# Relative-position bias of an attention layer: rows made in an earlier stage, four heads per accumulator, one transpose per four heads, no loops

### What is the reference?

```python
attn = softmax(einsum('bhsd,bhtd->bhst', q, k) * scale)
rel_idx = jnp.arange(S)[:, None] - jnp.arange(S)[None, :] + (S - 1)
rel_bias = bias_table[rel_idx].transpose(2, 0, 1)
attn = attn + rel_bias[None]
out = jnp.einsum('bhst,bhtd->bhsd', attn, v)
```

### What does the change do?

The table is now loaded, turned, reduced by its last row and stored to G by a class `BiasRows`, beside the layernorm `n2` ahead of the first layer's routed attention, far earlier. The reversed values are kept in the order key tile, head, batch, column, so that a head's weights are read in place, without a copy to a slot. Four heads share an accumulator: each has 32 partitions, and its four key tiles are accumulated there. One transpose per 128 queries then turns four heads at once, and VectorE adds four heads with one instruction per batch. The Hankel tiles are loaded in sets of four, with two sets of buffers, so the third set waits for the first group's products. All loops are unrolled.

```diff
+class BiasRows:
+    def __init__(self, st, K, table, G, stored):
+        self.K, self.table, self.G, self.stored, self.R = K, table, G, stored, table.shape[0]
+        self.tb, self.gt, self.last = st.sb("table", [P, 4, NH]), st.sb("rows", [NH, S]), st.sb("last", [NH, 1])
+        self.pt = st.ps("table_turned", [NH, N])
...
+    def on_sync(self, sp):
+        full = self.R // P * P
+        sp.dma_start(self.tb[:, 0:full // P, :], self.table[0:full, :].rearrange("(t p) h -> p t h", p=P)).then_inc(self.loaded, 16)
+        sp.dma_start(self.tb[0:self.R - full, full // P, :], self.table[full:self.R, :]).then_inc(self.loaded, 16)
+        sp.wait_ge(self.padded, 1)
+        sp.wait_ge(self.filled, 1)
+        sp.dma_start(self.G, self.gt[:]).then_inc(self.stored, 16)
+        sp.wait_ge(self.stored, 16)
+
+    def on_tensor(self, pe):
+        pe.wait_ge(self.loaded, 32)
+        for t in range(self.R // P + 1):
+            n = min(P, self.R - t * P)
+            last = pe.transpose(self.pt[:, t * P:t * P + n], self.tb[0:n, t, :], self.K.ident[0:n, 0:n])
+        last.then_inc(self.turned, 1)
+
+    def on_scalar(self, act):
+        R = self.R
+        act.wait_ge(self.turned, 1)
+        act.mul(self.last[:], self.pt[:, R - 1:R], -1.0).then_inc(self.negated, 1)
+        act.wait_ge(self.negated, 1)
+        act.activation(self.gt[:, 0:R], self.pt[:, 0:R], ACT.Identity, bias=self.last[:, 0:1]).then_inc(self.filled, 1)
+
+    def on_gpsimd(self, pool):
+        pool.memset(self.gt[:, self.R:S], 0.0).then_inc(self.padded, 1)
...
+    HQ = 4
...
-        vr = st.sb("vr", [P, B, KT, D])
-        slot, hk = st.sb("slot", [P, 2, KT, B, HD]), st.sb("hankel", [P, 2, HW])
+        vr, hk = st.sb("vr", [P, KT, NH, B, HD]), st.sb("hankel", [P, 2 * HQ, HW])
...
                 sp.wait_ge(stored, 16)
+                for i in range(NH // HQ):
+                    if i >= 2:
+                        sp.wait_ge(od, i - 1)
+                    for j in range(HQ):
+                        src = bass.AP(G.tensor, (i * HQ + j) * S, [[1, P], [1, HW]])
+                        sp.dma_start(hk[:, i % 2 * HQ + j, :], src).then_inc(hl[i % 2], 16)
+                    if i == 0:
+                        sp.dma_start(crow[:], row(table[R - 1, :])).then_inc(loaded, 16)
...
+                pe.wait_ge(made, 2)
+                for k in range(KT):
+                    if k >= 2:
+                        pe.wait_ge(copied, k - 1)
+                    for b in range(B):
+                        last = pe.matmul(ps_r[:, k % 2, b, :], flip[:], V[:, b * TB + KT + k, :], start=True, stop=True)
                     last.then_inc(rev, 1)
...
+                def products(i):
+                    if i == 0:
+                        pe.wait_ge(copied, KT)
+                    elif i >= 2:
+                        pe.wait_ge(oc, i - 1)
+                    pe.wait_ge(hl[i % 2], 16 * HQ * (i // 2 + 1))
                     for k in range(KT):
-                        last = pe.matmul(ps_o[32 * k:32 * k + 32, j, :], slot[:, j, k, :, :].rearrange("p b d -> p (b d)"),
-                                         hk[:, j, (KT - 1 - k) * P:(KT - 1 - k) * P + N], start=True, stop=True)
+                        for j in range(HQ):
+                            at = (KT - 1 - k) * P
+                            last = pe.matmul(ps_o[32 * j:32 * j + 32, i % 2, :],
+                                             vr[:, k, i * HQ + j, :, :].rearrange("p b d -> p (b d)"),
+                                             hk[:, i % 2 * HQ + j, at:at + N], start=k == 0, stop=k == KT - 1,
+                                             skip_group_check=True)
                     last.then_inc(od, 1)
 
+                def finals(i):
+                    pe.wait_ge(oc, i + 1)
+                    if i >= 2:
+                        pe.wait_ge(yd, i - 1)
                     for t in range(KT):
-                        last = pe.matmul(ps_f[:, j, t * B * HD:(t + 1) * B * HD], ot[:, j, t * P:(t + 1) * P],
-                                         sel[:], start=True, stop=True)
+                        last = pe.transpose(ps_f[:, i % 2, t * P:(t + 1) * P], ot[:, i % 2, t * P:(t + 1) * P], K.ident[:])
                     last.then_inc(fd, 1)
 
+                for i in range(NH // HQ):
+                    products(i)
+                    if i:
+                        finals(i - 1)
+                finals(NH // HQ - 1)
...
+                for i in range(NH // HQ):
+                    dve.wait_ge(fd, i + 1)
+                    f = ps_f[:, i % 2, :].rearrange("p (t j b d) -> p t j b d", t=KT, j=HQ, b=B)
+                    for b in range(B):
+                        y = Y[:, b * TB:b * TB + KT, i * HQ * HD:(i + 1) * HQ * HD].rearrange("p t (j d) -> p t j d", j=HQ)
+                        last = dve.tensor_tensor(y, y, f[:, :, :, b, :], ALU.add)
+                    last.then_inc(yd, 1)
...
-        layernorm(nc, K, "n2", K.X, K.XN, K.XNT)
+        bias_stored = nc.alloc_semaphore("bias_rows_stored")
+        layernorm(nc, K, "n2", K.X, K.XN, K.XNT,
+                  beside=lambda st: BiasRows(st, K, a["L1_attn_bias_table"], G, bias_stored))
```

More of the change, by code:

```diff
@@ L195, in _ @@
                     fetch(sp)
+                if side is not None:
+                    side.on_sync(sp)
                 if gamma is not None:
@@ L264, in __init__ @@
         self.copied, self.merged = st.sem("w_copied"), st.sem("w_merged")
+    def on_sync(self, sp):
+        return
     def on_tensor(self, pe):
@@ L1910, in routed_attention, with on_sync, relative_bias @@
     project(nc, K, "m0_out", K.XNasT, A * WD, a["L0_ffn_Wo"], a["L0_ffn_bo"], turned=True)
-def relative_bias(nc, K, V, table, Y, G):
+class BiasRows:
[3 more added lines that the diff above has]
+        self.pt = st.ps("table_turned", [NH, N])
+        self.loaded, self.turned = st.sem("table_loaded"), st.sem("table_turned")
+        self.padded, self.filled, self.negated = st.sem("rows_padded"), st.sem("rows_filled"), st.sem("last_negated")
+    def on_sync(self, sp):
+        full = self.R // P * P
[19 more added lines that the diff above has]
+        pool.memset(self.gt[:, self.R:S], 0.0).then_inc(self.padded, 1)
+def relative_bias(nc, K, V, table, Y, G, stored):
     R = table.shape[0]
@@ L1923, in relative_bias @@
     KT = N // P
-    U = 2 * N
     HW = N + (KT - 1) * P
+    HQ = 4
     with Stage(nc, "bias") as st:
-        tb, gt = st.sb("table", [P, R // P + 1, NH]), st.sb("gt", [NH, U])
-        crow = st.sb("crow", [P, NH])
-        flip, sel = st.sb("flip", [P, P]), st.sb("sel", [P, 32])
-        vr = st.sb("vr", [P, B, KT, D])
-        slot, hk = st.sb("slot", [P, 2, KT, B, HD]), st.sb("hankel", [P, 2, HW])
[L1932 to L1937, removed]
+        crow, cs = st.sb("crow", [P, NH]), st.sb("cs", [P, B, D])
+        vr, hk = st.sb("vr", [P, KT, NH, B, HD]), st.sb("hankel", [P, 2 * HQ, HW])
+        ot, flip = st.sb("ot", [P, 2, N]), st.sb("flip", [P, P])
+        ps_r = st.ps("rev", [P, 2, 2, D])
+        ps_s, ps_o, ps_f = st.ps("sum", [P, B, D]), st.ps("o", [P, 2, N]), st.ps("f", [P, 2, N])
+        loaded, made, rev, copied, sums, chain = (st.sem(x) for x in ("loaded", "made", "rev", "copied", "sums", "chain"))
         hl = [st.sem(f"hankel{j}") for j in range(2)]
-        vs, od, oc, fd, yd = (st.sem(x) for x in ("vslot", "o", "ocopied", "final", "y"))
+        od, oc, fd, yd = (st.sem(x) for x in ("o", "ocopied", "final", "y"))
         with st.block() as block:
@@ L1942, in _ @@
             def _(sp):
[L1943 to L1948, removed]
-                sp.wait_ge(stored, 16)
[L1951 to L1960, removed]
+                sp.wait_ge(stored, 16)
+                for i in range(NH // HQ):
[6 more added lines that the diff above has]
+                        sp.dma_start(crow[:], row(table[R - 1, :])).then_inc(loaded, 16)
             @block.gpsimd
@@ L1964, in _ @@
                 pool.memset(flip[:], 0.0).then_inc(made, 1)
-                pool.memset(sel[:], 0.0).then_inc(made, 1)
-                pool.wait_ge(made, 2)
+                pool.wait_ge(made, 1)
                 pool.affine_select(out=flip[:], in_=flip[:], compare_op=ALU.not_equal, fill=1.0, base=-(P - 1),
                                    pattern=[[1, P]], channel_multiplier=1).then_inc(made, 1)
[L1969 to L1985, removed]
             @block.tensor
             def _(pe):
[L1989 to L1993, removed]
                 for b in range(B):
@@ L1997, in _ @@
                 last.then_inc(sums, 1)
[L1998 to L2004, removed]
-                    last.then_inc(rev, 1)
[L2007 to L2011, removed]
-                    for k in range(KT):
-                        last = pe.matmul(ps_o[32 * k:32 * k + 32, j, :], slot[:, j, k, :, :].rearrange("p b d -> p (b d)"),
-                                         hk[:, j, (KT - 1 - k) * P:(KT - 1 - k) * P + N], start=True, stop=True)
```

(22 more changed lines are left out.)

### Where does the old version spend its time?

How to read it: one execution, slowest core, us unless ns; L and a number is a source line. 1 busy time by engine, 2 the same in 40 slices (tenths; PEclk the granted TensorE clock), 3 DMA queues, 4 the chain that set the end, 5 groups by cost and what they waited for, 6 DMA issues and landing times. The chain is left out here.

```text
span 2887.4 us, 37973 instructions
## 1 busy us (share of the span) xinstructions
PE 2051.4 (71%) x13661; PEld 1045.7 (36%) x13661; DVE 1699.3 (59%) x3151; ACT 994.9 (34%) x1732; POOL 934.1 (32%) x1098
## 2 busy tenths in 40 slices
PE   7698878775689871999998824444839593348992
PEld 4233335224322350222222412331414273247991
DVE  4766635674378642788886157996683505445442
ACT  3467752330034330677667202110110211134330
POOL 2122211350234404576553111232361101342325
PEclk9789978897889985899999656555869796579996
DMA  5100000000100014001100220000101100342113
GB/s 178 42 23 21 21 13 19 1 2 13 21 1 1 6 45 174 23 27 30 34 27 8 85 81 8 2 2 15 60 29 40 35 0 5 109 161 85 52 45 98
DMA packets 82081, 118.57 MB, mean 41 GB/s; under 512 B 18981, under 2 KB 58929, under 8 KB 80881
## 3 DMA queue, kind: packets, MB, share of 16 engines
q1 hardware_dynamic: 73313, 104.29, 11.2%
q0 software_dynamic: 3664, 9.32, 1.1%
q10 hardware_dynamic: 4928, 2.62, 0.3%
HBM read 78.65 MB, written 37.29 MB: 40 GB/s over the span
## 5 line engine op out<-in xcount | busy, mean ns | idle before, releaser
L1234 DVE TENSOR_REDUCE a_mx<-a_SM 128x2 f32<-128x1024 f32 x256 | 300.6, 1217 | 66.6 <-PE a_SM L1116 66.6
L1217 ACT ACTIVATE a_P<-a_ST 128x512 f32<-128x512 f32 x512 | 280.5, 594 | 120.1 <-PE a_ST L1142 120.0
L924 ACT ACTIVATE a_P<-a_ST,a_scale 128x512 f32<-128x512 f32 (+3 forms) x384 | 206.3, 588 | 84.1 <-PE a_ST L836 82.5
L939 DVE TENSOR_REDUCE a_mx<-a_SM 128x2 f32<-128x1024 f32 (+1 forms) x192 | 176.2, 951 | 66.8 <-PE a_SM L801 37.8
L1142 PE MATMUL a_ST<-a_Q,a_K 98*128 98x512 bf16 (+1 forms) x512 | 178.9, 397 | 16.4 <-ACT a_P L1217 7.4
L771 POOL TENSOR_SCALAR_AFFINE_SELECT a_P<-a_P 128x128 f32<-128x128 f32 (+1 forms) x256 | 77.1, 306 | 242.7 <-ACT a_P L924 241.5
L1156 PE MATMUL a_OP<-a_P,a_V 128*32 128x512 f32 x1024 | 140.4, 622 | 0.0
L3106 POOL CAST work<-work 128x512 bf16<-128x512 f32 x92 | 73.5, 838 | 202.9 <-PE experts_py L3190 188.5
L3256 DVE TENSOR_TENSOR experts_hl<-work 128x512 bf16<-128x512 f32 x92 | 83.8, 969 | 89.6 <-POOL work L3106 89.6
L836 PE MATMUL a_ST<-a_Q,a_K 50*128 50x512 bf16 (+3 forms) x384 | 119.3, 358 | 24.1 <-ACT a_P L924 23.7
L1116 PE MATMUL a_SM<-a_K,a_Q 48*128 48x512 bf16 x512 | 83.7, 403 | 64.2 <-DMA a_K<-k_stacks 58.1
(11 more groups left out here) (548 smaller groups left out, 4874.4 us busy)
## 6 DMA issues: line engine op xcount, KB each, us to landing
work<-L_ffn_W SPq DMA_DIRECT2D x16, 1024.0 KB, 6.2
conv_tab<-dft_tables SPq DMA_DIRECT2D x8, 1024.0 KB, 4.7
bias_hankel<-bias_rows SPq DMA_DIRECT2D x16, 448.0 KB, 3.5
expert_rows<-zeros SPq DMA_DIRECT2D x1, 5888.0 KB, 23.1
experts_xs<-expert_rows SPq DMA_DIRECT2D x23, 256.0 KB, 2.9
expert_results<-params SPq DMA_DIRECT2D x23, 256.0 KB, 2.2
a_K<-k_parts SPq DMA_DIRECT2D x32, 96.0 KB
a_Q<-q_parts SPq DMA_DIRECT2D x32, 96.0 KB
```

Source lines behind the costliest of these rows:

```text
L924: act.activation(Pr[:, s % 2, u, j, c0:N], ST[:, u, c0:N], ACT.Exp, scale=kscale[:, 0:1]).then_inc(exp_done, 1)
L939: dve.tensor_reduce(mx[:, g % 2, qt, k0 // N, :], SM[:, c % 2, :, 0:kn], AX.X, ALU.max).then_inc(mx_read, 1)
L1217: act.activation(Pr[:, s % 2, u, j, :], ST[:, (4 * s + x) % 2, :], ACT.Exp, scale=scale).then_inc(exp_done, 1)
L1234: dve.tensor_reduce(mx[:, g % 2, qt, k0 // N, :], SM[:, c % 2, :, :], AX.X, ALU.max).then_inc(mx_read, 1)
```

### How fast was the old version?

| what | value |
|---|---|
| span | 2887.4 us |
| PE busy in the span | 2051.4 us (71%) |
| DVE, ACT, POOL busy | 1699.3, 994.9, 934.1 us |
| products of the bias (L2013) | 128 instructions, 30.0 us busy |
| selection matmuls (L2022) | 128 instructions, 29.6 us busy |
| Hankel loads from G | 16, 448.0 KB each, 3.5 us to landing (median) |
| first instructions of the stage, of the next stage | at 1600.05 us, 1679.88 us |

### Faster or slower?

The edit saved 1.2% of the run time.

The changed kernel takes 2835.97 us (median of 4 runs, 2832.53 to 2843.36) beside 2869.9 us before (4 runs, 2867.05 to 2874.61): a ratio of 0.9884, 95% interval 0.9860 to 0.9907, 33.9 us less. A second measurement, on another chip, gave 2840.9 beside 2876.8 us, 0.9878 (0.9858 to 0.9898).

What follows compares the result with a forecast made beforehand. The prediction took PE, nearly always busy at a clock of 0.53, to bound the heads after a serial entry. The stage saves 34 us, 5.7 of them in the entry; the earlier norm costs 1 us: 2836.5 us, range 2826 to 2850.

Steps and rivals of the forecast that it cites:

- a stage shortened by 34 us: Bias stage between two attention results and the following norm: ends near 1646 instead of 1679.6 us, saving 34 us.
- 1 us for the earlier norm: Earlier norm: ScalarE, idle 5.32 us before the square root, now waits for table, transposes and two operations; cost 1 us.
- PE sets the length of the heads: Bias stage, 16 heads: PE nearly always busy, 3.7 us each, 1.94 of them products and nearly all the rest selections.
- the clock of 0.53: Heads of the bias stage: PE's granted clock before the change, read as about the lower level.
- two of the four new groups run at the lower level: New heads: a group's products take about 3.5 us, or 7 at the lower clock; two groups at each, end near 1646.
- The sum for the heads: Stage end after four groups: near 1646 us with mixed clock, 1639 at the higher throughout, 1651 at the lower.
- two of about 4: Hankel loads of the later two sets: each leaves a gap of some 4 us at the higher clock.
- the 325 worked out from the profile before: Hankel loads: 117 GB/s at a share of 0.36, so four loads (1.84 MB) need 5.6 us, some 2 to land.
- The price of four transposes: New heads: four transposes per group cost 1.0 us, or 2.0 at the lower clock; selection cost 1.9 per head.
- The entry was put at 5.7 us less: Stage's first 20 us, serial: rows and table transposes move to the earlier norm, slot copies go; 5.7 us saved.
- the 9.45 us of before: Column sums in the entry: start at about 1600.3 instead of 1604.6 us and are done 9.45 us later.
- The strongest way to a slower kernel: Heads: accumulating products run in turn, 6.9 us per head, stage about 136 us, kernel 2926 us; chance of slower 0.02.

### Why the time was forecast rightly, and the reasons only in part

The forecast was 2836.5 us, from a stage shortened by 34 us and 1 us for the earlier norm; measured were 2836.0 us beside 2869.9, and 2840.9 beside 2876.8 on another chip. The main cause of the gain is TensorE's clock. Before, PE waited for a Hankel tile behind the first heads (1.44 us in one trace, 2.13 us in the other), the clock fell to 0.50 (1.2 GHz), and the products and selections in turns never brought it back, so the heads ran some 51 us at half speed. With eight Hankel buffers instead of two, and all else of the heads left as it was, the heads fell from 59.3 to 35.7 us, the stage from 73.9 to 48.6 us, and the kernel from 0.9976 (0.9960 to 0.9992) to 0.9909 (0.9891 to 0.9927) of the time before. One wait of 2.88 us put into that version took the heads back to 58.3 us, the stage to 73.0 us and the kernel to 0.9981 (0.9960 to 1.0003).

In the table each row adds to the one above it; "heads" is the time from the first product to the norm behind the stage, and "entry" below is what lies ahead of it.

| what differs from the step above | stage, us | heads, us, and clock | time against before |
|---|---|---|---|
| kernel before (two traces) | 79.8, 78.1 | 59.9, 59.6; 0.53, 0.54 | 1 |
| rows moved, loops written out | 73.9 | 59.3; 0.55 | 0.9976 |
| eight Hankel buffers instead of two | 48.6 | 35.7; 0.93 | 0.9909 |
| four heads per accumulator, no slots, selections kept | 45.9 | 34.5; 0.86 | 0.9893 |
| transposes instead of selections: the changed kernel (two traces) | 34.4, 34.7 | 23.0, 23.3; 0.93 | 0.9884, 0.9878 |

Point by point:

- That PE sets the length of the heads was right. With the selections put back, as many as before, the stage grew by 11 us in the trace, and the kernel took 0.9893 of the time before (0.9876 to 0.9910). The times alone do not show this step: the changed kernel's 0.9878 (0.9858 to 0.9898) overlaps with it.
- The step that failed is the one that took the clock of 0.53 for a property of the stage: the forecast let two of the four new groups run at the lower level and compared them with 3.7 us per old head. It priced what work was removed; it did not ask what had brought the clock down. In the order of the table about 25 of the stage's 44 us came with the buffers, nearly all of it the clock, 11 with the transposes, 3 with the accumulator and the slots, and some 5 with the rows moved. The step to four heads per accumulator regroups the buffers too, in two sets of four, so the 3 us are for the bundle.
- The sum for the heads, an end of the stage 46 us behind its start, was too long; measured were 34.4 and 34.7. One load wait of 3.20 us came instead of two of about 4: the loads of the two later sets moved 394 GB/s instead of the 325 worked out from the profile before, and the fourth set was in before PE had done the third group. The clock was back some 4 us behind the wait, where products of four heads stood in a row without selections between them. The price of four transposes, 1.0 us at the higher clock, was read from a row of 1.02 us that in truth ran at 0.50; at 1.0 four took 0.66 us.
- The entry was put at 5.7 us less; in the traces it went from 20.0 and 18.5 to 11.4 us. The column sums took 7.14 us at a clock of 1.0, not the 9.45 us of before, half of which ran at 0.50. The forecast had kept the 9.45. That PE no longer idled 4.84 us ahead of them does not explain it alone: with the rows moved and nothing else changed, PE idled 1.10 us, as in the changed kernel, and the sums still began at 0.50 and took 8.53 us. In the time this part is small: the rows moved alone gave 0.9979 (0.9968 to 0.9990), and making the rows in the bias stage again in the changed kernel gave 0.9864 (0.9831 to 0.9896), no measurable difference, though the stage was 4 us longer in the trace.
- The 1 us for the earlier norm was about right, for another reason. ScalarE was not late: the square root came 6.56 us behind the first statistics, before and after (6.88 us in the second trace of the changed kernel). But the next stage began 17.20 us behind these statistics instead of 16.02, released by a barrier behind the clearing of used semaphores, and whether the change adds that barrier or only moves it is not shown.
- The strongest way to a slower kernel, products in four column groups that would run one after another, did not come about: 32 product instructions took 3.64 us, in line with the attention's 16 in 1.92 us.
- Writing the loops out was worth nothing: alone it gave 1.0012 (1.0002 to 1.0022).

So the number came out more exactly than its reasons, and that is luck in part. The stage saved 10 us more than the forecast said, and the medians show some 7 to 12 us less than the traces of the stage; the two all but cancel. The rest of the kernel took 2794 to 2818 us in the profiled executions, in no order by version, a spread wider than the gap; whether some of the saving is given back elsewhere stays open.

The Trainium skill, "TensorE: Matmul & The Clock Gate", section "HAM oscillation — how this bites in real kernels", describes a matmul kernel that waits for a DMA, loses the clock and starts each next piece of work at the lower level. The falls behind DMA waits of 2.13 and 2.88 us agree with it. A fall behind 1.44 us and a wait of 3.79 us without one show that here the length of the wait alone did not decide. The same page of the Trainium skill, section "Part 1: The HAM clock gate", says that activity releases the throttle; here a PE without a gap in its rows stayed at 0.50 for 51 us, so busy rows alone did not bring the clock back, and the measurement decides.

### What carries over to other kernels?

Where a stage's rows show a busy PE at a granted clock of 0.5, look for what stood ahead of the fall before pricing the work: here one wait of 2.88 us cost 23 us of the heads, and more buffers for the loads gave more than a new way to do the work (25 us of the stage beside 14). A wait was not the only way to lose the clock: with the selections put back, it fell within 64 selections in a row that had no gap. In the traces of this study the heads got the clock back in a run of products (those of two or four heads). Products and selections in turns never brought it back; they kept a clock of 1.0 where nothing was waited for, and lost it in one trace behind waits of 0.17 to 0.76 us. Try a deeper set of buffers for the operand that the engine waits for: a third set took the changed kernel from 2840.9 to 2832.8 us.

### What did the runs show of the hardware that was not expected?

- The same turns of eight product and eight selection instructions ran at a clock of 1.0 for 20 us in one kernel and at 0.50 for 46 us in another, staying at the level at which they began. Per head that is 2.0 or 3.7 us.
- The length of a wait does not tell whether the clock falls. Behind 2.4 us of waiting for slot copies it was still 1.00 in the second trace of the kernel before, and 0.50 in the first. It fell to 0.50 behind waits of 1.44, 2.13, 2.88 and 3.20 us for a load, and stayed at 1.00 over one of 3.79 us. Which of two like waits does it was not settled.
- The clock can fall with no wait at all: 64 selections in a row, without a gap, ran at 1.00 for some 4 us and at 0.50 from then on (32 of them had taken 3.76 us, the 64 took 9.49).
- Four Hankel loads at once moved 394 GB/s at a DMA share of 1.02 to 1.05; worked out from the loads of the kernel before, one or two at a time, it would have been 325.
